# Softmax attention of a decoder layer: row maxima turned and loaded by groups of 8 heads, logits 15 heads behind the scores, two of a maximum's three parts made by GpSimd

## The chip, the cores and the metric

The kernel runs on one core of one Trainium2 chip. The metric is the device time of one execution in microseconds. Such an execution is the whole program: two decoder layers with their weights loaded from memory.

## What is computed

The reference chains six blocks, each followed by a layer norm over 128 features, on an input of 4 sequences of 256 tokens: a gated delta rule, a gated cross attention, a mixture of experts, a chunked linear attention, a softmax cross attention, and a gated feed-forward. The change lies in the fifth, the softmax attention with 16 heads of width 8:

```python
def _L1_xattn_ref(query, key, value, Wq, bq, Wk, bk, Wv, bv, Wo, bo):
    B, S = (4, 256); NUM_HEADS = 16; HEAD_DIM = 8
    Q = (query @ Wq + bq).reshape(b, -1, NUM_HEADS, HEAD_DIM).transpose(0, 2, 1, 3)
    K = (key @ Wk + bk) ...          # the same shape
    V = (value @ Wv + bv) ...
    scores = jnp.einsum('bhqd,bhkd->bhqk', Q, K) / jnp.sqrt(HEAD_DIM)
    attn = jax.nn.softmax(scores, axis=-1)
    out = jnp.einsum('bhqk,bhkd->bhqd', attn, V)
    return out.transpose(0, 2, 1, 3).reshape(b, -1, D_MODEL) @ Wo + bo
```

## The kernel before

The attention runs over 64 steps, one for each pair of a batch (4) and a head (16); a step handles 256 queries by 256 keys. Every step is computed twice on TensorE. The **score** pass (line 1582) puts queries on the partitions, so that VectorE can take the maximum of each query's row (`maxima`, line 1745). The **logit** pass (line 1610) computes the same product the other way round, with keys on the partitions. There a query's maximum has to be subtracted along a column, and this is done inside the matmul: queries and keys are held as bf16 parts on 48 rows, and three more rows of `Qt` hold the negated maximum, itself split into three bf16 parts, against rows of ones in `Kt`. ScalarE takes the exponential of the logits (line 1692), TensorE mixes the values with it (`mix`, line 1623), four heads at a time, and turns the results back to tokens (`to_tokens`, line 1635); VectorE divides by the sums (`normalise`, lines 1763 and 1764).

How a maximum gets from VectorE into `Qt`, for a whole batch of 16 heads at once: `turn_max` (line 1591, TensorE) transposes `mS` (128 queries by 32 columns) into a PSUM bank; `parts_of_max` (lines 1753 to 1758, VectorE) copies it out, casts it, subtracts, casts, subtracts and casts again; `load_max` (line 1811) issues six DMAs, three parts by two sides of 8 heads, of which each moves 16 rows of 128 values into a row of `Qt`. The SP queue issues them, but for the first batch, where ScalarE's queue takes one side. The logits of a batch wait for its six landings (`am_row`, in `logits_ready`).

The order is written out by hand, and every engine runs its own list in order. TensorE's list is one loop over t: in each round it issues the two halves of score s = t + AHEAD beside those of logits t, with AHEAD = 25, then `turn_max`, idle matmuls, `mix` and `to_tokens` where their steps come. The scores go round three PSUM banks and wait for the maximum three steps back; the logits go round two banks and wait for the exponential two steps back, or four banks once the scores are done with theirs (`WIDE`). Before the first logits there are 25 rounds of scores alone; after the last score, 25 rounds of logits alone. The idle matmuls (line 356) use data of no meaning.

The query rows of batches 1 to 3 are also loaded by DMA (`load_queries`, line 1803, 12 issues for a batch): batches 1 and 3 by the SP queue, ahead of and behind the first maxima, and batch 2 by ScalarE's, ahead of its share of the first maxima. GpSimd splits these queries into parts (lines 1709 and 1712) and ends with an addition (line 1724).

Of the kernel before, what the change touches and what calls it, by code (L numbers as in the profile page):

```python
# [14 lines left out]
BF16 = mybir.dt.bfloat16  # L15
I32 = mybir.dt.int32
U32 = mybir.dt.uint32
ALU = mybir.AluOpType
# [3 lines left out]
P = 128  # L22
D = 128
NB = 4
S = 256
# [59 lines left out]
def decoder(nc, x, ctx, xT_d, ctxT_d, consts, cbf, w, out):  # L85

    es = ExitStack()
    with es:
# [1363 lines left out]
        mS = sb("mS", [P, 2, 32])  # L1452
        mt = sb("mt", [32, 2, P])
        mb = sb("mb", [32, 2, 3, P], BF16)
# [17 lines left out]
        am_ps = sem("am_ps")  # L1472
        am_parts = sem("am_parts")
# [10 lines left out]
        AHEAD = 25  # L1484
# [3 lines left out]
        WIDE = 44  # L1488
# [64 lines left out]
        def pe_softmax(e):  # L1553
# [33 lines left out]
            def turn_max(b):  # L1587
                e.wait_ge(as_used, NSJ * (b + 1))
                if b >= 2:
                    e.wait_ge(ah_sb, 2 * (b - 2) + 1)  # L1590
                e.transpose(ps[0:32, 6, 0:P], mS[:, b % 2, :], K("ident")).then_inc(am_ps, 1)

            def logits_ready(t):

                b, h = divmod(t, AH)
                if t < WIDE + 2:
                    if t >= 2:
                        e.wait_ge(ap_sb, t - 1)
                elif t < WIDE + 4:
                    e.wait_ge(as_used, NB * NSJ)  # L1600
                else:
                    e.wait_ge(ap_sb, t - 3)
                if h == 0:
                    e.wait_ge(am_row[b % 2], 96 * (b // 2 + 1))
# [23 lines left out]
            def to_tokens(b, f):  # L1628

                e.wait_ge(ao_sb, b + 1)  # L1630
                if b or f:
                    e.wait_ge(ah_sb, 2 * b + f)
                e.wait_ge(am_parts, 3 * min(b + 2 + f, NB))
                for g in range(4):
                    m = e.transpose(ps[:, 6, g * P:(g + 1) * P], Ox[:, g * S + f * P:g * S + (f + 1) * P], K("ident"))
                m.then_inc(ac_ps, 1)


            for t in range(-AHEAD, NB * AH):
# [10 lines left out]
                if s % NSJ == 1 and 0 < s // NSJ <= NB:  # L1650
                    turn_max(s // NSJ - 1)
                if t < 0 and s > NSJ:
                    for i in range(4 if s == NSJ + 1 else 1):
                        idle_matmul(e, 3, 2 * S if s == NSJ + 1 else S)
                if t >= 0:
                    if t % 4 in (1, 2) and t > 4:
                        mix((t - 5) // 4, t % 4 - 1)
                    if s % NSJ in (14, 2) and t > AH:
                        to_tokens(t // AH - 1, int(s % NSJ == 2))
# [57 lines left out]
        def pool_queries(e):  # L1717
# [6 lines left out]
            e.tensor_tensor(xb[:, :, :], xN[:, :, :], abr[:, 1:2, :].broadcast_to([P, NT, D]), ALU.add).then_inc(pq_step, 1)  # L1724

        def dve_softmax(e):
# [12 lines left out]
            def maxima(s):  # L1739
                b, h = divmod(s, AH)  # L1740
                e.wait_ge(as_ps, s + 1)
                if h == 0 and b >= 2:
                    e.wait_ge(am_ps, b - 1)
                c = 16 * (h % 2) + h // 2 * 2
                e.tensor_reduce(mS[:, b % 2, c:c + 2], ps[:, SBANK[s % 3], :].rearrange("p (f k) -> p f k", f=HALVES),  # L1745
                                AX.X, ALU.max, negate=True).then_inc(as_used, 1)

            def parts_of_max(b):
                e.wait_ge(am_ps, b + 1)
                if b >= 2:  # L1750
                    e.wait_ge(am_row[b % 2], 96 * (b // 2))
                o = mb[:, b % 2]
                done(e.tensor_copy(mt[:, 0, :], ps[0:32, 6, 0:P]))
                for i in range(3):
                    e.tensor_copy(o[:, i, :], mt[:, min(i, 1), :]).then_inc(am_parts, 1)
                    if i < 2:
                        e.wait_ge(am_parts, 3 * b + i + 1)
                        done(e.tensor_tensor(mt[:, 1, :], mt[:, i, :], o[:, i, :], ALU.subtract))
# [8 lines left out]
            for b in range(NB):  # L1767
                for r in range(NSJ):
                    maxima(b * NSJ + r)
                    if r == 2 and b >= 3:  # L1770
                        normalise(b - 3, 1)
                    if r == NSJ - 2 and b >= 2:
                        normalise(b - 2, 0)
                parts_of_max(b)
            for b, f in ((NB - 3, 1), (NB - 2, 0), (NB - 2, 1), (NB - 1, 0), (NB - 1, 1)):
                normalise(b, f)
# [18 lines left out]
        def load_queries(e, b):  # L1795

            e.wait_ge(slot_clear, 3)
            for c, n in PAIRS_Q:
# [7 lines left out]
        def load_max(e, b, sides):  # L1806
            for c in range(3):
                e.wait_ge(am_parts, 3 * b + c + 1)
                for i in sides:
                    row = 64 * i + NR + c  # L1810
                    e.dma_start(Qt[b][row:row + 1, :, :].rearrange("o h (f t) -> o (h f) t", f=2),
                                mb[16 * i:16 * i + 16, b % 2, c, :]).then_inc(am_row[b % 2], 16)

        def sync_softmax(e):
# [3 lines left out]
            load_queries(e, 1)  # L1818
            load_max(e, 0, (0,))
            load_queries(e, 3)  # L1820
            for b in range(1, NB):
                load_max(e, b, (0, 1))
# [182 lines left out]
```

## Time and profile before

| what | us |
|---|---|
| median of three executions (lowest, highest) | 474.75 (473.38, 475.79) |
| the profiled execution: its own time / its span | 474.31 / 472.5 |
| TensorE matmul, VectorE, ScalarE, GpSimd busy | 336.2, 256.7, 152.4, 109.6 |
| first score of the attention starts at | 299.25 |
| first logits start at / last exponential starts at | 317.48 / 371.93 |

The span is the time from the first to the last instruction of the profiled execution; its own time has 1.8 us more around it. Times in the rows are microseconds from the span's start. In a row of the timeline stand the start, the duration, the engine, the line, the operation, what is written and read, how many instructions were merged, and in brackets how long the engine was idle before it and what ended that. SPq and ACTq are the issuing of DMAs on those queues; "x6" there lasts from the first issue's start to the last one's end.

### The profile page before, as it was taken

Reading aid. Unit: us, or ns where it says so; the run is one execution under the profiler, and the core shown is the slowest. Engines: PE = TensorE matmul, PEld = TensorE weight load, DVE = VectorE, ACT = ScalarE, POOL = GpSimd, SP = SyncE. Lnnn points to the kernel's source line nnn. Section 1 sums busy time; section 2 is a strip of 40 time slices with the busy share of each in tenths; the row PEclk is TensorE's granted clock in tenths of the full one; section 3 lists DMA queues with packets and bytes.
Section 4 is the critical chain, followed back from the end, with each engine's and each line's share of the span. In section 5 each row is a group of like instructions: output and inputs, shape, how many; then the busy total and the mean of one; then the engine's idle time right before and its main releaser. Section 6 shows DMA issues by size and latency. Waiting matters only on the chain.

```text
span 472.5 us, 8226 instructions
## 1 busy us (share of the span) xinstructions
PE 336.2 (71%) x3084; PEld 200.6 (42%) x3084; DVE 256.7 (54%) x830; ACT 152.4 (32%) x275; POOL 109.6 (23%) x139
## 2 busy tenths in 40 slices
PE   1950066647799381797488939798777779999992
PEld 0440044445587150486155636322223354444461
DVE  2489744377558962264475776988881164000005
ACT  4699011101354012253031011216677534211220
POOL 1039999000000006777900000800000000000000
PEclk9995555557599675799589968857999989999997
DMA  8998400050000101620420000210000000000001
GB/s 152 239 187 209 107 18 19 18 182 1 0 2 0 79 1 39 153 69 17 123 56 1 2 1 0 57 36 13 2 2 4 1 0 2 0 0 0 1 0 44
DMA packets 33494, 21.74 MB, mean 46 GB/s; under 512 B 7703, under 2 KB 30879, under 8 KB 33456
## 3 DMA queue, kind: packets, MB, share of 16 engines
q1 hardware_dynamic: 31024, 19.62, 17.4%
q0 software_dynamic: 928, 1.06, 0.8%
q10 hardware_dynamic: 1504, 0.55, 0.6%
q8 instruction: 25, 0.41, 0.4%
q14 instruction: 13, 0.11, 0.1%
HBM read 15.65 MB, written 4.60 MB: 43 GB/s over the span
## 4 chain that ended last, share of the span: by engine, by line
PE 56%; DVE 26%; issue 5%; DMA 4%; POOL 4%; ACT 3%; SPq 1%; DVEq 0%; POOLq 0%; ACTq 0%
PE ps L1866 12%; PE ps L356 4%; PE ps L1582 4%; PE ps L1623 3%; DVE work L410 3%; PE ps L579 3%; DVE mS L1745 3%; PE ps L375 2%; POOL y_tok L1029 2%; DVE S L560 2%; DVE ps L417 2%; PE ps L1259 2%; PE ps L609 2%; PE ps L915 2%; PE ps L598 2%
## 5 line engine op out<-in xcount | busy, mean ns | idle before, releaser
L356 PE MATMUL ps<-cb 128*128 128x256 bf16 (+1 forms) x165 | 37.0, 377 | 39.3 <-DMA xs_scr<-xNe,pos 12.0
L1866 PE MATMUL ps<-work,arena 128*128 128x512 f32 x128 | 55.1, 592 | 0.0
L356 PEld LDWEIGHTS ps<-cb 128*128 128x128 bf16 x165 | 18.7, 117 | 57.5 <-issue 18.7
L1745 DVE TENSOR_REDUCE mS<-ps 128x2 f32<-128x512 f32 x64 | 40.2, 680 | 4.3 <-PE ps L1582 4.1
L1692 ACT ACTIVATE work<-ps 128x512 f32<-128x512 f32 x64 | 35.9, 597 | 20.1 <-PE ps L1610 19.2
L1866 PEld LDWEIGHTS ps<-work,arena 128*128 128x128 f32 x128 | 24.3, 190 | 30.6 <-issue 30.6
L349 DVE TENSOR_TENSOR zN<-ps,xNe 128x512 f32<-128x512 f32 x4 | 2.8, 692 | 63.3 <-PE ps L1873 59.7
L384 ACT COPY xT<-ps 128x512 f32<-128x512 f32 x10 | 5.9, 585 | 78.1 <-PE ps L375 78.1
L1024 POOL DMA_INDIRECT xs_scr<-xNe,pos x8 | 7.9, 987 | 98.3 <-DVE pos L1133 96.2
L1890 ACT ACTIVATE work<-ps,fsc 128x512 f32<-128x512 f32 x16 | 10.3, 687 | 45.9 <-PE ps L1866 45.9
L591 PE MATMUL ps<-cst,zN 32*128 32x32 f32 x64 | 5.2, 406 | 27.7 <-ACT work L490 27.7
L1623 PE MATMUL ps<-work,arena 128*32 128x256 f32 x256 | 21.1, 406 | 3.1 <-ACT work L1692 3.1
L1029 POOL DMA_INDIRECT y_tok<-arena x21 | 20.5, 975 | 8.8 <-DVE arena L1160 4.5
L1097 ACT ACTIVATE work<-ps,arena 128x128 f32<-128x128 f32 x42 | 13.1, 363 | 26.0 <-PE ps L1066 26.0
L410 POOL TENSOR_TENSOR work<-arena,xb 128x480 f32<-128x480 f32 (+14 forms) x15 | 11.9, 795 | 28.7 <-DVEq L542 28.7
L1582 PE MATMUL ps<-work,arena 64*128 64x256 bf16 x64 | 16.5, 370 | 2.7 <-DVE mS L1745 1.7
L1709 POOL CAST work<-work 128x256 bf16<-128x256 f32 x9 | 3.5, 404 | 58.6 <-ACT work L1681 58.2
L410 DVE TENSOR_TENSOR work<-arena,ps 128x480 f32<-128x480 f32 (+14 forms) x30 | 16.6, 589 | 0.2 <-DVE ps L540 0.2
L1386 DVE TENSOR_TENSOR work<-ps,cst 128x512 f32<-128x512 f32 x16 | 11.0, 690 | 10.3 <-PE ps L1259 10.1
L591 PEld LDWEIGHTS ps<-cst,zN 32*128 32x128 f32 x64 | 4.1, 305 | 28.2 <-ACT work L490 27.8
L579 PE MATMUL ps<-work,cst 128*128 128x480 f32 (+14 forms) x60 | 15.8, 424 | 0.0
L1582 PE MATMUL ps<-w,arena 64*128 64x256 bf16 x64 | 11.4, 271 | 6.1 <-DVE mS L1745 4.9
(302 smaller groups left out, 750.0 us busy)
## 6 DMA issues: line engine op xcount, KB each, us to landing
w<-in_w SPq DMA_DIRECT2D x1, 1792.0 KB, 17.6
w<-in_w SPq DMA_DIRECT2D x2, 896.0 KB, 9.9
xs_scr<-zero SPq DMA_DIRECT2D x1, 1354.5 KB, 14.2
arena<-xs_scr SPq DMA_DIRECT2D x3, 451.5 KB, 4.9
arena<-in_h1T SPq DMA_DIRECT2D x1, 1024.0 KB, 5.7
arena<-in_h2T SPq DMA_DIRECT2D x1, 1024.0 KB, 7.8
work<-in_b SPq DMA_DIRECT2D x1, 896.0 KB, 4.4
k_scr<-work SPq DMA_DIRECT2D x8, 96.0 KB
```

What stands on the lines that cost most here:

```text
L356: e.matmul(ps[:, bank, 0:cols], ident_bf, cb[:, P:P + cols], start=True, stop=True)
L410: e.tensor_tensor(t4, pairs, rhs[a][:, :, :, s:s + 1].broadcast_to([P, NB, nj, n]), ALU.mult).then_inc(count, 1)
L579: e.matmul(ps[:, 2 + i % 4, 0:n], K("bones"), prod[:, lag % 2, h * n:(h + 1) * n], start=True, stop=True).then_inc(n_ps, 1)
L1029: e.indirect_dma_start(y_tok, bass.IndirectOffsetOnAxis(ap=xse[:, s, D:D + 1].bitcast(U32), axis=0), ys[:, s, :], None, bounds_check=T - 1 ...
L1097: i = e.activation(hT[:, s % 4, f * P:(f + 1) * P], ps[:, 2 + s % 2, f * P:(f + 1) * P], ACT.Gelu, bias=w1c[:, s % 4, FF + f:FF + f + 1])
L1386: e.tensor_tensor(blocks(CL, k % 8), blocks(ps, k % 4), K("causal")[:, 0:P].unsqueeze(1).unsqueeze(1).broadcast_to([P, 2, 2, P]), ALU.mult ...
L1582: m = e.matmul(ps[:, SBANK[s % 3], f * S:(f + 1) * S], Qt[b][q, h // 2, f * P:(f + 1) * P], Kt[b][q, h // 2, :], start=True, stop=True)
L1623: m = e.matmul(ps[32 * i:32 * i + 32, 4 + g // 2, (g % 2) * S:(g % 2 + 1) * S], Vx[:, 2 * b + f, 4 * g + i, :], Pb[:, (4 * u + i) % 8, f * ...
L1692: e.activation(Pb[:, t % 8, :], ps[:, lbank(t), :], ACT.Exp).then_inc(ap_sb, 1)
L1745: e.tensor_reduce(mS[:, b % 2, c:c + 2], ps[:, SBANK[s % 3], :].rearrange("p (f k) -> p f k", f=HALVES), AX.X, ALU.max, negate=True).then_ ...
L1866: i = e.matmul(ps[:, j % 8, :], wt[:, k, m * P:(m + 1) * P], src[:, blk, k, :], start=(k == 0), stop=(k == 3))
L1890: e.activation(dst[:, blk, m, :], ps[:, j % 8, :], ACT.Gelu, scale=fsc[:, 2 + layer, m:m + 1]).then_inc(gel_ok, 1)
```

## The change

Maxima now travel by groups of `GH` = 8 heads, so there are 8 transposes, 8 blocks of VectorE and 8 times six DMAs of 8 rows each. VectorE makes the first part straight from PSUM and what is left of it; GpSimd casts that, subtracts and casts again. The logits follow 15 heads behind the scores, and wait for rows at every eighth head. `WIDE` follows AHEAD. One idle matmul of 256 columns stands in each of the score rounds 3 to 14, where before there were four of 512 columns behind the first transpose and one of 256 in each of the rounds 18 to 24. The SP queue puts half of batch 3's query loads ahead of the first maxima and the rest between the first groups.

On the SP queue, after the key rows (`w<-k_scr`), the query rows (`arena<-work`) and the maxima's rows (`arena<-mb`) stand before the change in this order:

```order
L1791 DMA w<-k_scr 8x2048
L1803 DMA arena<-work 8x8x256 x12
L1811 DMA arena<-mb 1x16x128 x3
L1803 DMA arena<-work 8x8x256 x12
L1811 DMA arena<-mb 1x16x128 x18
L1913 DMA out_y<-xNe 128x4x128 x2
```

and after it:

```order
L1804 DMA w<-k_scr 8x2048
L1817 DMA arena<-work 8x8x256 x18
L1826 DMA arena<-mb 1x8x128 x3
L1817 DMA arena<-work 8x8x256 x4
L1826 DMA arena<-mb 1x8x128 x6
L1817 DMA arena<-work 8x8x256 x2
L1826 DMA arena<-mb 1x8x128 x36
L1931 DMA out_y<-xNe 128x4x128 x2
```

Six query loads have moved ahead of the first maxima, and 21 issues of maxima have become 45.

On VectorE, from the values' bias to the first maxima's parts, there stands before:

```order
L1733 TENSOR_TENSOR arena<-ps,abr 128x64x8 x2
L1745 TENSOR_REDUCE mS<-ps 128x2 x16
L1753 COPY mt<-ps 32x128
L1755 CAST mb<-mt 32x128
L1758 TENSOR_TENSOR mt<-mt,mb 32x128
L1755 CAST mb<-mt 32x128
L1758 TENSOR_TENSOR mt<-mt,mb 32x128
L1755 CAST mb<-mt 32x128
```

and after:

```order
L1750 TENSOR_TENSOR arena<-ps,abr 128x64x8 x2
L1763 TENSOR_REDUCE mS<-ps 128x2 x9
L1770 CAST mb<-ps 16x128
L1771 TENSOR_TENSOR mt<-ps,mb 16x128
L1763 TENSOR_REDUCE mS<-ps 128x2 x8
```

The block is two instructions instead of six, stands behind one more maximum than the group needs, and comes twice as often; the other four now run on GpSimd, as three, behind the addition that ended its list.

The diff, cut to its core:

```diff
-        AHEAD = 25
+        AHEAD = 15
+        GH = 8
+        NG = NB * AH // GH
...
-        WIDE = 44
+        WIDE = 52
...
-            def turn_max(b):
-                e.wait_ge(as_used, NSJ * (b + 1))
-                if b >= 2:
-                    e.wait_ge(ah_sb, 2 * (b - 2) + 1)
-                e.transpose(ps[0:32, 6, 0:P], mS[:, b % 2, :], K("ident")).then_inc(am_ps, 1)
+            def turn_max(g):
+                e.wait_ge(as_used, GH * (g + 1))
+                if g == 0:
+                    e.wait_ge(q0_sb, HP // 2)
+                if tokens["turned"]:
+                    e.wait_ge(ah_sb, tokens["turned"])
+                e.transpose(ps[0:16, 6, 0:P], mS[:, g % 2, :], K("ident")).then_inc(am_ps, 1)
+                tokens["maxima"] += 1
...
-                if h == 0:
-                    e.wait_ge(am_row[b % 2], 96 * (b // 2 + 1))
+                if t % GH == 0:
+                    g = t // GH
+                    e.wait_ge(am_row[g % 2], 96 * (g // 2 + 1))
...
-                e.wait_ge(am_parts, 3 * min(b + 2 + f, NB))
+                e.wait_ge(am_rest, tokens["maxima"])
+                tokens["turned"] += 1
...
-                if s % NSJ == 1 and 0 < s // NSJ <= NB:
-                    turn_max(s // NSJ - 1)
-                if t < 0 and s > NSJ:
-                    for i in range(4 if s == NSJ + 1 else 1):
-                        idle_matmul(e, 3, 2 * S if s == NSJ + 1 else S)
+                if s % GH == 1 and 0 < s // GH <= NG:
+                    turn_max(s // GH - 1)
+                if t < 0 and s > 2:
+                    idle_matmul(e, 3, S)
...
-                    if s % NSJ in (14, 2) and t > AH:
+                    if s % NSJ in (5, 13) and t > AH:
...
+            for g in range(NG):
+                e.wait_ge(am_rest, g + 1)
+                e.tensor_copy(mb[:, g % 2, 1, :], mt[:, g % 2, :]).then_inc(am_mid, 1)
+                e.wait_ge(am_mid, 2 * g + 1)
+                e.tensor_tensor(mt[:, g % 2, :], mt[:, g % 2, :], mb[:, g % 2, 1, :], ALU.subtract).then_inc(am_mid, 1)
+                e.wait_ge(am_mid, 2 * g + 2)
+                e.tensor_copy(mb[:, g % 2, 2, :], mt[:, g % 2, :]).then_inc(am_parts, 1)
...
-            def parts_of_max(b):
-                e.wait_ge(am_ps, b + 1)
-                if b >= 2:
-                    e.wait_ge(am_row[b % 2], 96 * (b // 2))
-                o = mb[:, b % 2]
-                done(e.tensor_copy(mt[:, 0, :], ps[0:32, 6, 0:P]))
-                for i in range(3):
-                    e.tensor_copy(o[:, i, :], mt[:, min(i, 1), :]).then_inc(am_parts, 1)
-                    if i < 2:
-                        e.wait_ge(am_parts, 3 * b + i + 1)
-                        done(e.tensor_tensor(mt[:, 1, :], mt[:, i, :], o[:, i, :], ALU.subtract))
+            def first_part_of_max(g):
+                e.wait_ge(am_ps, g + 1)
+                if g >= 2:
+                    e.wait_ge(am_row[g % 2], 96 * (g // 2))
+                done(e.tensor_copy(mb[:, g % 2, 0, :], ps[0:16, 6, 0:P]))
+                e.tensor_tensor(mt[:, g % 2, :], ps[0:16, 6, 0:P], mb[:, g % 2, 0, :], ALU.subtract).then_inc(am_rest, 1)
...
-            for b in range(NB):
-                for r in range(NSJ):
-                    maxima(b * NSJ + r)
-                    if r == 2 and b >= 3:
-                        normalise(b - 3, 1)
-                    if r == NSJ - 2 and b >= 2:
-                        normalise(b - 2, 0)
-                parts_of_max(b)
-            for b, f in ((NB - 3, 1), (NB - 2, 0), (NB - 2, 1), (NB - 1, 0), (NB - 1, 1)):
+            for s in range(NB * NSJ):
+                maxima(s)
+                b, r = divmod(s, NSJ)
+                if s % GH == 0 and s:
+                    first_part_of_max(s // GH - 1)
+                if r in (6, 14) and b >= 2:
+                    normalise(b - 2, int(r == 14))
+            first_part_of_max(NG - 1)
+            for b, f in ((NB - 2, 0), (NB - 2, 1), (NB - 1, 0), (NB - 1, 1)):
...
-        def load_max(e, b, sides):
-            for c in range(3):
-                e.wait_ge(am_parts, 3 * b + c + 1)
+        def load_max(e, g, sides=(0, 1)):
+            b, k = divmod(g, AH // GH)
+            for c, (ready, count) in enumerate(((am_rest, g + 1), (am_mid, 2 * g + 1), (am_parts, g + 1))):
+                e.wait_ge(ready, count)
                 for i in sides:
                     row = 64 * i + NR + c
-                    e.dma_start(Qt[b][row:row + 1, :, :].rearrange("o h (f t) -> o (h f) t", f=2),
-                                mb[16 * i:16 * i + 16, b % 2, c, :]).then_inc(am_row[b % 2], 16)
+                    e.dma_start(Qt[b][row:row + 1, 4 * k:4 * k + 4, :].rearrange("o h (f t) -> o (h f) t", f=2),
+                                mb[8 * i:8 * i + 8, g % 2, c, :]).then_inc(am_row[g % 2], 16)
 
         def sync_softmax(e):
             e.wait_ge(slot_clear, 2)
             for b in range(NB):
                 load_keys(e, b)
             load_queries(e, 1)
+            load_queries(e, 3, (0,))
             load_max(e, 0, (0,))
-            load_queries(e, 3)
-            for b in range(1, NB):
-                load_max(e, b, (0, 1))
+            load_queries(e, 3, (1,))
+            load_max(e, 1)
+            load_queries(e, 3, (2,))
+            for g in range(2, NG):
+                load_max(e, g)
```

## Rows read from the trace of the kernel before

**Rows 1.** Stage: length; busy PE, PEld, DVE, ACT, POOL (instructions); granted clock; DMA.

```profile
317.50:353.90 36.40, 28.81 (x322) 10.07 (x321) 29.70 (x60) 24.74 (x43) 0.00 (x0) 0.91 0.03 8
```

**Rows 2.** Timeline of TensorE: first transpose, idle matmuls, first logits.

```profile
309.38 0.39 PE L1591 MATMUL ps<-cst,mS 128*32 128x128 f32 x1
309.57 1.91 PE L356 MATMUL ps<-cb 128*128 128x512 bf16 x4
...
317.48 0.39 PE L1610 MATMUL ps<-arena,work 64*128 64x256 bf16 x1
```

**Rows 3.** Timeline of VectorE: the first batch's maxima and the start of their parts.

```profile
299.67 9.65 DVE L1745 TENSOR_REDUCE mS<-ps 128x2 f32<-128x512 f32 x16 [0.48 <-PE ps L1582]
309.81 0.28 DVE L1753 COPY mt<-ps 32x128 f32<-32x128 f32 x1 [0.49 <-PE ps L1591]
310.12 0.21 DVE L1755 CAST mb<-mt 32x128 bf16<-32x128 f32 x1
310.37 0.28 DVE L1758 TENSOR_TENSOR mt<-mt,mb 32x128 f32<-32x128 f32 x1
```

**Rows 4.** Timeline of the two DMA-issuing queues up to the first logits.

```profile
295.70 8.14 SPq L1803 DMA_DIRECT2D arena<-work  x12
310.37 1.85 SPq L1811 DMA_DIRECT2D arena<-mb  x3
...
300.61 8.02 ACTq L1803 DMA_DIRECT2D arena<-work  x11
310.37 2.13 ACTq L1811 DMA_DIRECT2D arena<-mb  x3
```

**Rows 5.** SP: later row loads; line 1811: ns min/median/max of an issue; landing.

```profile
325.31 3.73 SPq L1811 DMA_DIRECT2D arena<-mb  x6
...
354.01 4.52 SPq L1811 DMA_DIRECT2D arena<-mb  x6
...
L1811 SPq DMA_DIRECT2D arena<-mb x21: 502/589/1441, 310.4 to 357.9; - x21
...
DMA to landing us min/median/max: 1.6/1.7/2.9
```

**Rows 6.** Timeline of GpSimd: the end of its splitting of queries, and its last addition.

```profile
302.08 0.40 POOL L1709 CAST work<-work 128x256 bf16<-128x256 f32 x1
302.56 0.67 POOL L1712 TENSOR_TENSOR work<-work 128x256 f32<-128x256 f32 x1
...
303.65 2.17 POOL L1724 TENSOR_TENSOR xb<-xNe,abr 128x1024 f32<-128x1024 f32 x1
```

**Rows 7.** Timeline of TensorE at full clock: the starts of three rounds in a row.

```profile
330.05 0.28 PE L1582 MATMUL ps<-w,arena 64*128 64x256 bf16 x1
...
330.94 0.28 PE L1582 MATMUL ps<-w,arena 64*128 64x256 bf16 x1
...
331.21 0.27 PE L1582 MATMUL ps<-w,arena 64*128 64x256 bf16 x1
```

**Rows 8.** Timeline of TensorE at half clock: two mixes, one round apart.

```profile
321.32 1.08 PE L1623 MATMUL ps<-work,arena 128*32 128x256 f32 x8
...
322.87 1.08 PE L1623 MATMUL ps<-work,arena 128*32 128x256 f32 x8
```

**Rows 9.** Timeline of ScalarE: exponentials 55 to 57, and the last, 63.

```profile
366.27 1.57 ACT L1692 ACTIVATE work<-ps 128x512 f32<-128x512 f32 x3 [0.29 <-PE ps L1610]
...
371.93 0.60 ACT L1692 ACTIVATE work<-ps 128x512 f32<-128x512 f32 x1 [0.29 <-PE ps L1610]
```

**Rows 10.** Stages as in rows 1, cut where the granted clock changes.

```profile
303.50:323.90 20.40, 19.63 (x92) 5.01 (x92) 17.64 (x32) 5.14 (x8) 2.32 (x2) 0.50 0.20 39
323.90:380.00 56.10, 42.95 (x481) 17.87 (x477) 30.08 (x72) 36.85 (x63) 0.00 (x0) 1.00 0.01 3
```

**Rows 11.** DMA queues, 299 to 374 us: instruction packets, MB, share.

```profile
q8 instruction: 5, 0.08, 0.5%
```

**Rows 12.** The same, 352 to 360 us.

```profile
q8 instruction: 1, 0.02, 1.0%
```

More of the change, by code:

```diff
@@ L1451, in decoder @@
         Ox = work[:, 8 * T:9 * T]
-        mS = sb("mS", [P, 2, 32])
-        mt = sb("mt", [32, 2, P])
-        mb = sb("mb", [32, 2, 3, P], BF16)
+        mS = sb("mS", [P, 2, 16])
+        mt = sb("mt", [16, 2, P])
+        mb = sb("mb", [16, 2, 3, P], BF16)
         bq8 = sb("bq8", [P, 1])
@@ L1472, in decoder @@
         am_ps = sem("am_ps")
+        am_rest = sem("am_rest")
+        am_mid = sem("am_mid")
         am_parts = sem("am_parts")
@@ L1585, in score @@
                     m.then_inc(as_ps, 1)
-            def turn_max(b):
-                e.wait_ge(as_used, NSJ * (b + 1))
-                if b >= 2:
-                    e.wait_ge(ah_sb, 2 * (b - 2) + 1)
-                e.transpose(ps[0:32, 6, 0:P], mS[:, b % 2, :], K("ident")).then_inc(am_ps, 1)
+            def turn_max(g):
[6 more added lines that the diff above has]
+                tokens["maxima"] += 1
+            tokens = {"turned": 0, "maxima": 0}
             def logits_ready(t):
@@ L1657, in pe_softmax @@
                         mix((t - 5) // 4, t % 4 - 1)
-                    if s % NSJ in (14, 2) and t > AH:
-                        to_tokens(t // AH - 1, int(s % NSJ == 2))
+                    if s % NSJ in (5, 13) and t > AH:
+                        to_tokens(t // AH - 1, int(s % NSJ == 13))
             mix(NB * AH // 4 - 1, 0)
@@ L1741, in maxima @@
                 e.wait_ge(as_ps, s + 1)
[L1742 to L1745, printed above, removed]
-                                AX.X, ALU.max, negate=True).then_inc(as_used, 1)
-            def parts_of_max(b):
-                e.wait_ge(am_ps, b + 1)
-                if b >= 2:
-                    e.wait_ge(am_row[b % 2], 96 * (b // 2))
-                o = mb[:, b % 2]
-                done(e.tensor_copy(mt[:, 0, :], ps[0:32, 6, 0:P]))
-                for i in range(3):
-                    e.tensor_copy(o[:, i, :], mt[:, min(i, 1), :]).then_inc(am_parts, 1)
-                    if i < 2:
-                        e.wait_ge(am_parts, 3 * b + i + 1)
-                        done(e.tensor_tensor(mt[:, 1, :], mt[:, i, :], o[:, i, :], ALU.subtract))
+                g = s // GH
+                if s % GH == 0 and g >= 2:
+                    e.wait_ge(am_ps, g - 1)
+                c = 8 * (h % 2) + h % GH // 2 * 2
+                e.tensor_reduce(mS[:, g % 2, c:c + 2], ps[:, SBANK[s % 3], :].rearrange("p (f k) -> p f k", f=HALVES),
+                                AX.X, ALU.max, negate=True).then_inc(as_used, 1)
+            def first_part_of_max(g):
[4 more added lines that the diff above has]
+                e.tensor_tensor(mt[:, g % 2, :], ps[0:16, 6, 0:P], mb[:, g % 2, 0, :], ALU.subtract).then_inc(am_rest, 1)
             def normalise(b, f):
@@ L1793, in load_keys, with load_queries @@
                     row += n * AD
-        def load_queries(e, b):
+        def load_queries(e, b, parts=(0, 1, 2)):
             e.wait_ge(slot_clear, 3)
-            for c, n in PAIRS_Q:
+            for c in parts:
+                n = PAIRS_Q[c][1]
                 e.wait_ge(qp_ok[1], parts_so_far(b) + c + 1)
```

## The prediction, made before the changed kernel ran

> **What bounds the kernel now.** I read the stages first. Between the first logits and the last score (317.5 to 353.9 us) no engine is full: TensorE is busy 28.81 of 36.40, VectorE 29.70, ScalarE 24.74 [rows 1]. The engines hand work round in a ring of few banks, so this stage is paced by hand-overs, not by one engine. Before it scores run alone, after it logits alone. So three pieces make up the attention: scores alone, both, logits alone. The logits begin at 317.48 [rows 2], the last exponential at 371.93 [rows 9]: 54.4 us for 64 rounds.
>
> Second, what releases the first logits. The first 16 maxima end 9.65 us after 299.67 [rows 3], the transpose starts at 309.38 [rows 2], and the row loads leave both queues from 310.37 to about 312.5 [rows 4]. With a landing of 1.7 [rows 5] they are there by 314.2, three us before round 25 asks for them. So today's row loads are hidden, here and in the later batches, where a transpose comes 8 rounds ahead of its logits (batch 1: turned in round 8, needed in round 16).
>
> Third, the clock. TensorE is granted half speed, 1.2 GHz, from 303.5 to 323.9 and full speed, 2.4 GHz, until 380 [rows 10]. It rises just after the first two mixes [rows 8].
>
> **The change, part by part.** The whole change lies between 299 and 372 us. What comes before is the same, and what comes after too, only shifted.
>
> *Start of the logits.* They now need eight heads. Maxima come every 0.60 us (9.65 / 16) [rows 3], so the eighth is ready near 304.5 and the ninth, behind which VectorE's new block stands, near 305.1. The block is a cast and a subtraction, 0.28 each by the copy from PSUM and the subtraction, 0.6 with the gap [rows 3]: first part and remainder are there near 305.8. GpSimd is free at 303.65 + 2.17 = 305.8 as well [rows 6]; its cast, subtraction and cast cost at most 0.40 + 0.67 + 0.40 = 1.5 for twice the columns [rows 6], so all parts exist near 307.3. Then the queues decide. SP has 12 query loads until 303.84 and six more at 8.14 / 12 = 0.68, so until 307.9; its three row loads end near 309.8. ScalarE's query loads end at 308.63; its three row loads took 2.13 [rows 4], the last starting some 1.5 after the first, at 310.2, and landing 1.7 to 2 later. **First logits at 312.0** (bounds 311.5 and 313), 5.5 earlier. TensorE, at round 15 by 309 or 310, waits two or three us for them. The idle matmuls lie in this slack: one of 256 columns is about half of 1.91 / 4 = 0.48 [rows 2], and twelve of them only shorten the wait. Without the wait they would cost at most 12 x 0.4 = 5 us.
>
> *A group of eight rounds.* This is the new wait. Group g+1 is turned in round 8g+2, and its logits stand in round 8g+8, only six rounds later. Everything in TensorE's list behind that wait stops, the scores too, and with them VectorE; only the exponentials already fed go on. From one group's first logits to the next: three rounds up to the transpose, 0.27 + 0.89 + 0.27 [rows 7] and a little wait for the first exponential, 1.5; the transpose until VectorE begins, 309.38 to 309.81, 0.4 [rows 2, 3]; the block, 0.6; a hand-over to SP, 0.05; six issues on SP alone, 3.73 / 6 = 0.62 each [rows 5], so 3.15 to the start of the last; its landing, 1.7 [rows 5]. **Sum 7.4 us a group.** GpSimd's 1.5 lies beside the first four issues (2.5) and costs nothing; were SP's issues free, it would stand on the path. The bounds: an issue of 0.50 and a landing of 1.6 give 6.7, which is under the pace of the rest; a burst as at 354.01 (4.52, and a landing of up to 2.9) gives 8.2 to 9.4.
>
> What the rest needs for eight rounds: from 323.9, where round 7 begins, to the last exponential at 371.93 [rows 9] are 56 rounds in 48.0 us, 0.86 each, 6.9 for eight. That holds the old blocks of VectorE, about 1.7 each; the new ones are shorter but twice as many, so I leave it. 6.9 is under 7.4: each group waits about 0.5 us for its rows.
>
> *The sum.* Seven groups lie between the first logits and those of round 56: 7 x 7.4 = 51.8. The first two run at least partly at half clock, where a round with a mix takes 1.55 instead of 0.89 [rows 7, 8]; half-clock rounds and transposes ahead of the mixes add about 0.8 in all. The last eight rounds take, from row to row, what exponential 56 to 63 take now, 366.8 to 371.93 [rows 9], and 0.45 ahead of it for its logits, 0.28 [rows 7], and the hand-overs: 5.6. So the last exponential starts at 312.0 + 51.8 + 0.8 + 5.6 = 370.2, 1.7 earlier than now.
>
> Against that stand disturbed bursts. Of the four bursts of row loads one took 0.8 longer, and in its stretch lies one instruction packet [rows 12]; there are five of these in 75 us [rows 11]. Today the slack hides such a burst. In the new form loads are in flight 4.9 of each 7.4 us, so of the 3.5 packets in 52 us about 2.3 fall on them: 1.8 us. The net is +0.1. VectorE's four blocks of six instructions against eight of two, a saving of 2 us of its time, is inside the group's sum, and so are normalise and to_tokens, which are only moved to rounds without a transpose.
>
> The profiled execution took 474.31, so the sum gives 474.4 on it. The median of the runs is 474.75, 0.44 above that execution. I take **474.5**.
>
> The ranking of issue against landing matters here, since rows 5 show 3.73 for six issues and 1.7 for a landing. The Trainium skill ("DMA: Bandwidth & Descriptors", section "Issuing engines are not separate DMA queues") says that the time a sequencer needs to start a DMA is usually small beside the DMA itself. The trace does not agree for rows of this size. By that rule the chain would lose most of its 3.15 and the first rival below would hold.
>
> **The rivals.**
>
> *The loads are hidden after all.* Moving 8 rows and not 16 might make an issue and a landing shorter, and if the chain falls under 6.9 the groups run at the pace of the rest. Then there is no wait for 7 x 0.5 = 3.5 us and no disturbance to pay: 474.4 - 3.5 - 1.8 + 0.8 (some bursts still show) = 469.9, and with half of it 472. For it: the shortest of the 21 issues was 0.50 [rows 5]. Against it: query loads with many more pieces cost 0.68 on the same queue, hardly more than the row loads' 0.62 [rows 4, 5], so an issue seems to have a price of its own.
>
> *The clock falls during the waits* (slower). TensorE now stands still before every eighth round. If that brings it back to 1.2 GHz, or keeps it there after the first mixes, a group takes four rounds at +0.66 [rows 7, 8], and with its plain rounds and turns about 2.5 us more. It decides from one such group beyond the first two; two of them give 479.4, one 476.9. Against it: between 323.9 and 380 TensorE stood still for 13.2 of 56.1 us [rows 10], and kept full speed. The Trainium skill ("TensorE: Matmul & The Clock Gate", section "A second HAM failure mode: psum-queue depth-cycling") tells of kernels in which short stops between groups of matmuls made the clock swing. Rows 10 do not show that at this density, so its chance is small.
>
> *The chain is longer than its parts* (slower): each hand-over through GpSimd and SP 0.3 later than here, or every second group disturbed. 7 x 0.3 = 2.1 and one burst more give 477.3.
>
> *The change doesn't do what it says*: the idle matmuls from round 3 on hold full speed from the start. The half-clock term of 0.8 goes; the chain paces the groups all the same, 473.7, which lies in the forecast.
>
> **How the numbers follow.** Forecast (loads late by about half a us a group, 472.4 to 476.7): 0.60. Loads hidden, 469.5 to 472.3: 0.18. Clock low for further groups, 476.9 to 480: 0.10. Longer chain, 476.7 to 479: 0.12. A measurement of this kernel can tell about 0.5%, 2.4 us, from no change, so faster is under 472.35 and slower is over 477.1. Faster: 0.18 from the second case and 0.03 from the forecast's edge, 0.21. Slower: 0.08 of the clock, 0.08 of the chain and 0.03 of the edge, 0.19. Same: 0.60. The range 471.0 to 477.8 leaves out about one in ten at each end.
>
> **What would show it.** Right: logits from about 312; starts of rounds 8, 16, ..., 56 spaced 7.4 to 7.8, each released by a DMA at the new load_max line; last exponential within 2 us of 371.9 at the same place. Wrong: groups spaced at 7 or less with no wait for rows; a granted clock of 0.5 after 325; GpSimd's last part later than SP's fourth issue; or a queue that is still busy with query loads when a group's parts are ready.

## The result, and the profile after

The changed kernel took 481.71 us (median of four executions, 480.12 to 487.32) against 474.06 of the kernel before beside it (470.86 to 475.79): 1.016 times, 95% interval 1.012 to 1.020. It is slower by some 7.5 us, where 474.5 and no difference were forecast. The profile shown here is of a later run of the same kernel, unaltered: 481.05 (479.40 to 482.42), 1.019 times (1.014 to 1.023), its span 478.3. The first run's profiled execution, 487.32, was in a slower state, and the ratio leaves it out.

> The changed kernel again, unaltered, for a second profile. Theory A (each group of eight rounds waits for its rows, and in these waits TensorE's granted clock falls to half): 479 to 483 us, group starts 7.8 to 9 us apart, the granted clock at half for 15 us or more between the start of the second group and the last exponential. Theory B (the row chain alone is the loss, the half clock in the first profile was chance): 479 to 483 us, groups evenly about 7.8 apart and full clock from the first mixes on.

TensorE's timeline after, with the first score, the starts of the groups 0, 1, 2, 4 and 6, which are all that DMAs release, one transpose, and the last logits. The number in brackets is the time it had stood still:

```profile
298.23 0.61 PE L1586 MATMUL ps<-work,arena 64*128 64x256 bf16 x6 [0.29 <-DVE arena L1750]
...
312.76 0.37 PE L1586 MATMUL ps<-work,arena 64*128 64x256 bf16 x1 [4.52 <-DMA arena<-mb]
...
321.03 0.37 PE L1586 MATMUL ps<-work,arena 64*128 64x256 bf16 x1 [0.90 <-DMA arena<-mb]
...
329.89 0.27 PE L1586 MATMUL ps<-work,arena 64*128 64x256 bf16 x1 [1.79 <-DMA arena<-mb]
...
347.12 0.27 PE L1586 MATMUL ps<-w,arena 64*128 64x256 bf16 x1 [1.49 <-DMA arena<-mb]
...
348.63 0.28 PE L1597 MATMUL ps<-cst,mS 128*16 128x128 f32 x1
...
363.47 0.27 PE L1586 MATMUL ps<-w,arena 64*128 64x256 bf16 x1 [2.42 <-DMA arena<-mb]
```

Before, no matmul of this stage waited for a DMA. Now TensorE stops five times for its rows, 11.1 us in all. And the clock, which rose once before [rows 10], falls again twice. Stages after, as in rows 10 (each stretch begins some 0.7 us ahead of the clock's change, so that 0.96 and 0.55 stand for full and half):

```profile
323.90:330.60 6.70, 4.32 (x57) 1.67 (x60) 4.70 (x9) 3.53 (x7) 0.98 (x3) 0.96 0.01 2
330.60:337.50 6.90, 6.14 (x53) 1.57 (x45) 4.82 (x9) 4.61 (x8) 0.98 (x3) 0.55 0.02 4
337.50:364.80 27.30, 19.61 (x235) 8.23 (x231) 20.00 (x40) 16.07 (x28) 2.93 (x9) 0.99 0.02 3
364.80:371.60 6.80, 5.73 (x39) 1.75 (x37) 0.56 (x2) 3.99 (x7) 0.98 (x3) 0.55 0.01 3
```

Each of the two stretches at about half clock begins within 2 us of the end of a stop: of 1.79 us until 329.89, and of 2.42 until 363.47.

ScalarE's timeline after, as in rows 9: the first exponentials, and number 55 to the last.

```profile
313.41 1.08 ACT L1702 ACTIVATE work<-ps 128x512 f32<-128x512 f32 x2 [2.12 <-PE ps L1620]
...
372.29 2.24 ACT L1702 ACTIVATE work<-ps 128x512 f32<-128x512 f32 x4 [2.00 <-PE ps L1620]
374.83 2.24 ACT L1702 ACTIVATE work<-ps 128x512 f32<-128x512 f32 x4 [0.29 <-PE ps L1620]
377.95 0.60 ACT L1702 ACTIVATE work<-ps 128x512 f32<-128x512 f32 x1 [0.88 <-PE ps L1620]
```

From the first score (298.23) to the last exponential (377.95) are 79.7 us; before it was 371.93 - 299.25 = 72.7 [rows 9]. These 7.0 are the whole difference: what follows the last exponential takes 100.3 after and 100.5 before, and the first score comes 1.0 earlier, so the span grows by 5.8. Against the sum of the prediction (all times from the first score; exponential 56 is the second of the four from 372.29, near 372.8):

| term | predicted | after |
|---|---|---|
| first exponential | 12.75 + 0.45 = 13.2 | 15.2 |
| seven groups, disturbances included | 51.8 + 0.8 + 1.8 = 54.4 | 59.4 |
| exponential 56 to the last | 5.6 - 0.45 = 5.15 | 5.15 |
| last exponential | 72.75 | 79.7 |

The chain of waits after, from a transpose to the group that it releases, shows where a group's time goes (start, us, what):

```profile
323.62 0.33 PE ps L1597
323.95 0.02 issue
323.97 0.29 DVE mb L1770
324.26 0.02 issue
324.29 0.29 DVE mt L1771
324.57 0.02 issue
324.59 0.68 SPq L1826
325.27 0.04 issue
325.31 0.67 SPq L1826
325.99 0.04 issue
326.03 0.63 SPq L1826
326.67 0.04 issue
326.71 0.64 SPq L1826
327.35 0.04 issue
327.39 0.64 SPq L1826
328.03 0.04 issue
328.07 1.68 DMA arena<-mb
329.75 0.14 issue
329.89 0.27 PE ps L1586
```

The order is the forecast's: transpose, VectorE, five issues, the landing that counts from the start of the sixth. GpSimd is not in it. 0.35 to the block, 0.62 for it, 3.48 for the issues, 1.68 for the landing and 0.14 until TensorE starts make 6.27. With 1.51 from the group's start to the transpose (347.12 to 348.63) an undisturbed group at full clock takes 7.8; the shortest here, 347.12 to 354.79, took 7.67. Its end is a near tie: the sixth issue starts at 352.97, so that with a landing of 1.68 the rows come at 354.65, 0.14 ahead of TensorE's start as above, while a maximum ends at 354.70. From exponential to exponential the seven groups took 8.27, 8.65, 9.07, 8.15, 7.67, 8.68 and 8.87. Groups 3 and 7, whose starts no DMA releases, come at the end of the half-clock stretches: there TensorE's own work was as late as the rows, or later.

The same view ahead of the first logits:

```profile
308.55 0.70 ACTq L1826
309.25 0.04 issue
309.29 3.33 DMA arena<-mb
312.62 0.14 issue
312.76 0.37 PE ps L1586
```

The last of ScalarE's row loads takes 3.33 to land, twice the 1.68.

And ahead of group 6, from the third issue on:

```profile
358.59 0.63 SPq L1826
359.22 0.37 issue
...
360.97 2.36 DMA arena<-mb
```

This burst of loads is a disturbed one, as the prediction foresaw: a gap of 0.37 between two issues and a landing of 2.36 make it some 1.0 us longer than that of group 2. The stop of 2.42 ahead of the second half-clock stretch is partly this.

### The profile page after: what moved, and what is told of

Read it like the earlier page. It is cut to its first block, busy times and chain, and to the rows that moved or that the text cites. A ratio compares the mean times of both kernels' runs of the same rounds, so it can differ in the third digit from the quotient of the medians.

```text
span 485.5 us, 8299 instructions
## 1 busy us (share of the span) xinstructions
PE 341.7 (70%) x3089; PEld 202.1 (42%) x3089; DVE 256.1 (53%) x822; ACT 153.1 (32%) x275; POOL 117.3 (24%) x163
## 4 chain that ended last, share of the span: by engine, by line
PE 52%; DVE 24%; DMA 6%; issue 5%; SPq 4%; ACT 3%; POOL 3%; ACTq 2%; DVEq 0%; POOLq 0%
PE ps L1884 11%; PE ps L1633 4%; DVE work L410 3%; PE ps L579 3%; PE ps L356 2%; PE ps L375 2%; DVE ps L417 2%; SPq L1826 2%; DMA arena<-mb 2%; PE ps L1259 2%; ACTq L1817 2%; PE ps L1586 2%; DVE S L560 2%; PE ps L915 2%; PE ps L1076 2%
## 5 line engine op out<-in xcount | busy, mean ns | idle before, releaser
L356 PE MATMUL ps<-cb 128*128 128x256 bf16 (+1 forms) x166 | 35.8, 362 | 39.9 <-DMA xs_scr<-xNe,pos 11.9
L1763 DVE TENSOR_REDUCE mS<-ps 128x2 f32<-128x512 f32 x64 | 41.2, 680 | 18.9 <-PE ps L1586 18.8
L1633 PE MATMUL ps<-work,arena 128*32 128x256 f32 x256 | 27.1, 508 | 1.2 <-ACT work L1702 1.2
L1586 PE MATMUL ps<-work,arena 64*128 64x256 bf16 x64 | 14.6, 335 | 9.7 <-DMA arena<-mb 6.7
L1586 PE MATMUL ps<-w,arena 64*128 64x256 bf16 x64 | 13.0, 304 | 8.1 <-DMA arena<-mb 4.7
L1076 PE MATMUL ps<-w,work 128*128 x84 | 14.8, 299 | 1.4 <-issue 1.2
```

The costliest lines, as they stand in the source:

```text
L356: e.matmul(ps[:, bank, 0:cols], ident_bf, cb[:, P:P + cols], start=True, stop=True)
L1076: m = e.matmul(ps[:, 6 + s % 2, 0:D], hT[:, s % 4, f * P:(f + 1) * P], w2[:, f, bass.ds(k, 1), :].rearrange("p o d -> p (o d)"), start=(f ...
L1586: m = e.matmul(ps[:, SBANK[s % 3], f * S:(f + 1) * S], Qt[b][q, h // 2, f * P:(f + 1) * P], Kt[b][q, h // 2, :], start=True, stop=True)
L1633: m = e.matmul(ps[32 * i:32 * i + 32, 4 + g // 2, (g % 2) * S:(g % 2 + 1) * S], Vx[:, 2 * b + f, 4 * g + i, :], Pb[:, (4 * u + i) % 8, f * ...
L1763: e.tensor_reduce(mS[:, g % 2, c:c + 2], ps[:, SBANK[s % 3], :].rearrange("p (f k) -> p f k", f=HALVES), AX.X, ALU.max, negate=True).then_ ...
```

## The experiments

The theory after the first result: rows that arrive late at every group, by a chain of which five issues on one queue are the largest part, and a clock that falls in the waits; besides, a first group that lands late. Its rivals: the chain alone, without the clock; the late first group alone; GpSimd's hand-over; more row loads that cost by themselves; a lag of 15 that is wrong even without waits. All edits are made to the changed kernel unless said otherwise. The kernels ran in three sets; the kernel before had a median of 473.54 in the first (the changed kernel again, and the first three below), 472.91 in the second (the next four) and 473.88 in the third (the last four).

**Without row loads after the first group.** The loads of groups 1 to 7 and the waits for them are left out, so the maxima aren't subtracted there.

```diff
-                if t % GH == 0:
+                if t == 0:
...
-            load_max(e, 1)
             load_queries(e, 3, (2,))
-            for g in range(2, NG):
-                load_max(e, g)
```

> The changed kernel without the row loads of groups 1 to 7 and without the waits for them: the logits of these groups are taken without their maxima subtracted. All work on VectorE, GpSimd and TensorE stays. Theory A: 470 to 473 us, groups 6.5 to 7 apart, full clock from the first mixes to the end. Theory B: 470 to 474 us as well, but stretches at half clock stay. Theory C (only the late first group costs): no gain, 479 to 482 us.

471.77 us (470.92 to 476.18), 1.000 times before (0.996 to 1.003), 9.3 under the changed kernel. Groups of 6.4 to 7.4, last exponential 69.5 after the first score. One window of it (columns as in rows 1):

```profile
322.40:369.00 46.60, 37.16 (x442) 14.43 (x440) 31.30 (x65) 33.61 (x58) 5.87 (x18) 1.00 0.01 2
```

The clock never falls. So everything that is lost against the kernel before comes from the rows of the groups 1 to 7 and the waits for them; the lag of 15 as such loses nothing, even with the late first group (first exponential at 15.2), which this run still has. It does not win much either.

**Idle matmuls in the waits.** Four idle matmuls of 512 columns stand at the end of each round ahead of a row wait, so that TensorE works while the rows travel.

```diff
+                    if t % GH == GH - 1 and t < NB * AH - 1:
+                        e.wait_ge(ap_sb, t)
+                        for i in range(4):
+                            idle_matmul(e, lbank(t + 1), 2 * S)
```

> The changed kernel with four idle matmuls of 512 columns at the end of every eighth logit round, ahead of the wait for rows, into the bank that the next logits overwrite. The waits stay. Theory A: the clock holds at full through the groups, groups 7.7 to 8 apart, 475 to 478 us. Theory B: the waits cost the same, 480 to 483 us, and where the rows are there already the idle matmuls add up to 0.9 us a group.

477.75 us (474.32 to 480.01), 1.009 times (1.006 to 1.013), 3.3 under the changed kernel although TensorE has more to do. Its stages:

```profile
303.90:321.30 17.40, 12.67 (x70) 3.59 (x70) 10.33 (x19) 5.87 (x9) 2.71 (x7) 0.50 0.27 35
321.30:375.50 54.20, 43.05 (x468) 16.72 (x472) 32.37 (x65) 34.01 (x59) 5.87 (x18) 1.00 0.02 4
```

After the first rise the clock stays up, and the groups still take 7.75 to 8.7: together 56.8, against 59.4. This parts the two: about 2.6 us of the stage is the clock, the rest the chain and its disturbances. Of the 2.6, 0.6 lie in the first two groups, where the clock in this run also rose 3 us sooner after the first score; some 2.0 belong to the two falls.

**A lag of 23.** AHEAD is 23 and WIDE 44, and normalise and to_tokens move with it; a transpose then comes 14 rounds ahead of its logits.

```diff
-        AHEAD = 15
+        AHEAD = 23
...
-        WIDE = 52
+        WIDE = 44
```

> The changed kernel with the logits 23 heads behind the scores in place of 15 (the steps of to_tokens and normalise moved along, four banks from step 46); groups of 8 and GpSimd's part stay. A group then has 14 rounds from its transpose to its logits and not six. Theory A and B: no wait for rows and no fall of the clock inside, 472 to 476 us, as before the change. Theory C: 478 or more, since the groups would not matter.

473.71 us (471.37 to 475.04), 1.000 times (0.997 to 1.004). No matmul waits for rows, and the clock rises once, at 323.4; a window that begins just ahead of it:

```profile
322.00:370.00 48.00, 38.12 (x443) 14.62 (x437) 27.62 (x57) 35.11 (x61) 4.90 (x15) 0.99 0.02 3
```

As many row loads as in the changed kernel, on the same queue, then cost nothing: it is their place, not their number.

**The first group's rows first.** SP issues all six behind batch 1's queries, and batch 3's queries come later; ScalarE's queue keeps only queries.

```diff
             load_queries(e, 2)
-            load_max(e, 0, (1,))
...
-            load_queries(e, 3, (0,))
-            load_max(e, 0, (0,))
-            load_queries(e, 3, (1,))
+            load_max(e, 0)
+            load_queries(e, 3, (0,))
             load_max(e, 1)
+            load_queries(e, 3, (1,))
+            load_max(e, 2)
             load_queries(e, 3, (2,))
-            for g in range(2, NG):
+            for g in range(3, NG):
```

> The first group's six row loads are issued by SP right behind batch 1's query loads; ScalarE's queue keeps only its queries, and batch 3's query loads stand behind the rows of groups 0, 1 and 2. Nothing else differs from the changed kernel. Theory A (of the +7 us of the attention, 2 are a first group whose rows stand behind queries, the other 5 are the chain of each later group and the falling clock): the first exponential comes 2 us earlier after the first score, at about 13 instead of 15.2, the groups keep their 8.2 to 9, and the median comes to 478 to 479.5. Theory B (the first group's rows cost nothing in the end, since the chain of the second group starts from the scores and not from the first logits): first exponential earlier, but the later ones at the same place, 480 to 481. Theory C (the late start is the main cause): 475 or less.

478.20 us (476.15 to 480.30), 1.013 times (1.008 to 1.018), 2.9 under the changed kernel. Its chain of waits ahead of the first logits:

```profile
306.57 0.68 SPq L1825
307.24 0.04 issue
307.29 1.68 DMA arena<-mb
308.97 0.14 issue
309.10 0.37 PE ps L1586
```

The landing is 1.68 again (that the rows left ScalarE's queue and that six of SP's query loads now stand behind them are not parted here), and the first exponential comes 12.9 after the first score, not 15.2. The groups keep their 8.1 to 9.2. So the late first group was worth its 2 to 3 us, and no more.

**Row loads on two queues.** From group 1 on, ScalarE's queue issues three of the six, one behind each of the exponentials 3, 4 and 5 of the group before.

```diff
+                if t % GH in (3, 4, 5) and t // GH + 1 < NG:
+                    load_max(e, t // GH + 1, (1,), (t % GH - 3,))
...
-            for g in range(2, NG):
-                load_max(e, g)
+            for g in range(2, NG):
+                load_max(e, g, (0,))
```

> From the second group on, three of the six row loads of a group are issued by ScalarE's queue, behind the exponentials 3, 4 and 5 of the group before, and three by SP. Nothing else differs from the changed kernel. Theory A (the issues on one queue are the largest term of a group's chain, 3.3 of 7.7 us, and the wait they leave makes the clock fall): the chain loses about 1.7 to 2 us, falls under the 6.9 that the rest needs, the groups come at 7 to 7.4, no half clock after the first two groups, and the median is 472 to 475. Theory B (the landing of the rows sets the wait and the issues are small beside it, or ScalarE's exponentials are held up by as much as SP is relieved): groups stay at 7.7 or more and the median at 478 to 482.

473.74 us, the median of ten executions. Nine spread from 465.31 to 478.81, all under the changed kernel's shortest (479.40), and one took 692.57, for which no trace was kept. The ratio of 0.991 to before (0.987 to 0.995) rests on the four shortest; by the median, against 472.91, the two are alike. The median is 7.3 under the changed kernel. In the profiled execution the groups take 6.8 to 8.1, 51.4 together, and after 325.8 the clock is full:

```profile
325.80:372.00 46.20, 35.72 (x425) 13.91 (x425) 29.69 (x60) 33.07 (x56) 5.28 (x17) 1.00 0.02 3
```

SP now needs 2.0 to 2.3 for its three issues, not 4.04 to 4.47 for six. This is the term that set the chain. Not all of it came back: in one group the landing took 3.37, with one of the instruction packets of rows 11 and 12 in its stretch, and TensorE waited 1.46.

**GpSimd's part on VectorE.** The three instructions go back to VectorE, behind its block.

```diff
-            for g in range(NG):
-                e.wait_ge(am_rest, g + 1)
-                e.tensor_copy(mb[:, g % 2, 1, :], mt[:, g % 2, :]).then_inc(am_mid, 1)
...
                 e.tensor_tensor(mt[:, g % 2, :], ps[0:16, 6, 0:P], mb[:, g % 2, 0, :], ALU.subtract).then_inc(am_rest, 1)
+                e.wait_ge(am_rest, g + 1)
+                e.tensor_copy(mb[:, g % 2, 1, :], mt[:, g % 2, :]).then_inc(am_mid, 1)
...
```

> The three instructions that make a maximum's second and third part run on VectorE again, right behind its block, and not on GpSimd; the rest is the changed kernel. Theory A (GpSimd's 1.1 us lies beside SP's first issues and costs nothing): the chain keeps its length; VectorE has some 0.9 us more to do in each group, of which it has the time while TensorE waits for rows; 480 to 482.5. Theory B (the hand-over through GpSimd delays SP's later issues): groups shorter by 0.3 or more each, 477 to 479.

481.04 us (477.88 to 483.25), 1.016 times (1.010 to 1.021): the changed kernel's time. In the profiled execution, the longest (483.25), the groups at full clock took 7.6 to 8.0, as long as the changed kernel's shortest (7.67). There the clock stayed full from 329.3 to 366.9, and the groups add up to 56.6 only; then it was at half until beyond the last exponential, and what follows took 104.3 and not 100.3. GpSimd's share neither costs nor gains anything that these runs can tell.

**A lag of 21, the first rows first, no idle matmuls.** AHEAD 21, WIDE 46, normalise and to_tokens moved along, the queues as in the run with the first rows first, and:

```diff
-                if t < 0 and s > 2:
-                    idle_matmul(e, 3, S)
```

> Groups of 8 heads and GpSimd's parts stay; the logits lie 21 heads behind the scores (two rounds ahead of the kernel before's 25 less the first group's rows, 12 rounds from a transpose to its logits), the first group's six rows go ahead of batch 3's queries on SP, and the idle matmuls of the score rounds are left out. Theory A (what the lag of 15 costs is the wait for rows and the clock that falls in it; with a slack of six more rounds the rows are hidden, and what is left of the change, two thirds of VectorE's blocks gone, gains a little): no wait on the rows after the first group, groups of 7 us, half clock once, 469 to 472.5. Theory B (a shorter lag gains nothing since the ring of scores, maxima, logits and exponentials sets the time at any lag without waits): 472.5 to 474.5. Theory C (more row loads cost by themselves, wherever they stand): 476 or more.

466.72 us (465.04 to 467.02), 0.987 times before (0.983 to 0.990): faster than both kernels, and than any of the three expectations. Its two stages:

```profile
302.10:319.20 17.10, 15.41 (x83) 3.66 (x83) 15.68 (x30) 5.46 (x8) 6.13 (x13) 0.50 0.19 41
319.20:365.50 46.30, 37.40 (x437) 14.27 (x435) 28.33 (x58) 34.78 (x60) 4.90 (x15) 1.00 0.03 8
```

No matmul waits for rows. The first exponential comes 13.6 after the first score (18.9 before), the groups take 6.3 to 7.3, the last exponential is at 65.9. Three runs took this apart.

**The same with the idle matmuls put back.**

```diff
+                if t < 0 and s > 2:
+                    idle_matmul(e, 3, S)
```

> The version with a lag of 21 and the first group's rows ahead (last exponential 65.94 us after the first score, median 466.72), with the twelve idle matmuls of 256 columns in the score rounds 3 to 14 put back; nothing else differs from that version. With the lag of 15 these idle matmuls lay in a wait for rows; with the lag of 21 there is no such wait behind them. Theory A (they then stand on TensorE's path at half clock): the first exponential comes 3 to 5 us later than 13.62, and the median is 469.5 to 472. Theory B (VectorE's maxima set the pace of the score rounds, and the idle matmuls fill TensorE's gaps): 466 to 467.5.

469.12 us (467.52 to 470.80), 0.991 times (0.987 to 0.994). First exponential at 17.1. Where no wait covers them, the twelve delay the first exponential by 3.5 us and the whole by about 2.

**The kernel before without its idle matmuls in this stage.**

```diff
-                if t < 0 and s > NSJ:
-                    for i in range(4 if s == NSJ + 1 else 1):
-                        idle_matmul(e, 3, 2 * S if s == NSJ + 1 else S)
```

> The kernel before, with the idle matmuls of its score rounds left out (four of 512 columns behind the first transpose, seven of 256 in the rounds 18 to 24); nothing of the change. Theory A (the version with the lag of 21 gains by its shorter lag, its fewer blocks on VectorE and its hidden rows): the idle matmuls are worth 2 us here at most, first exponential 17 to 19 us after the first score, median 471 to 474. Theory B (that version gains because the idle matmuls are gone): first exponential near 15, median 467 to 469.

472.07 us (471.46 to 473.46), 0.996 times (0.995 to 0.998). So of the 6.2 that the version with the lag of 21 gains, leaving out idle matmuls gives some 1.8 by itself. The other 4.4 come with its shorter lag, its hidden rows and its smaller blocks on VectorE, which weren't taken apart.

**The changed kernel without its idle matmuls**, by the edit shown above for the lag of 21.

> The changed kernel with its twelve idle matmuls of the score rounds left out, and nothing else. Theory A (they lie in the wait for the first group's rows): first exponential at 15 us after the first score as with them, groups of 8 to 9 us, median 479 to 482; more of the stage may fall to half clock, which would add up to 2 us. Theory B (they cost time, as much as in the version with the lag of 21): first exponential 2 us earlier or more, median 476 to 478.

480.04 us (476.92 to 483.67), 1.013 times (1.008 to 1.018). First exponential at 15.2 as with them: under the wait for the first rows they were free.

**A lag of 15 with everything mended**: two queues, the first rows first, no idle matmuls.

> The changed kernel's lag of 15, with the first group's six rows ahead of batch 3's queries on SP, with three of the six row loads of every later group on ScalarE's queue, and without the idle matmuls. Theory A (waits for rows by the issues of one queue and the late first group are all that is wrong with the lag of 15): first exponential near 13, groups of 7 to 7.3 as with two queues, last exponential near 68 to 70 us after the first score, median 468 to 471; a lag of 21 (466.72) still is a little better, since a disturbed load shows here and not there. Theory B (the waits still bring the clock down in a group or two): 472 or more.

471.59 us (468.22 to 476.47), 0.994 times (0.991 to 0.996, by the seven shortest): between the two expectations. First exponential at 12.7; but its nine executions spread over 8 us, where those of the lag of 21 spread over 2. The profiled one is among the longest (475.98), so what makes the common ones isn't shown. A lag of 15 can be mended to somewhat under the kernel before; it stays behind the lag of 21.

## Why the prediction was wrong, point by point

- **What bounds the stage.** Right that the ring of hand-overs sets 6.9 for eight rounds: without row waits the groups took 7.0 on average.
- **Start of the logits, 312.0.** Wrong by 2 us. The issue of the last row load was placed well (11.0 after the first score, 11.06 measured); its "landing 1.7 to 2 later" was 3.33. The landing in rows 5 comes from loads with no query loads right ahead of them. These stood right behind twelve query loads on ScalarE's queue and eighteen on SP's. With all six on SP's, 2.4 us behind the last of twelve query loads, the last landed in 1.68.
- **A group of eight rounds, 7.4.** The order of the chain was right, two terms were small: five issues take 3.48, not 3.15, and 0.14 until TensorE starts wasn't counted. Moving 8 rows instead of 16 made an issue longer (0.63 at least, against a median of 0.59 [rows 5]), not shorter as the first rival had it. So a longer chain, a rival with 0.12, came too, but by its issues and not by the hand-overs through GpSimd that it named. With 7.75, between the 7.8 of this sum and the 7.67 of the shortest group, seven groups take 2.4 us more than with 7.4.
- **The clock falls during the waits, 0.10.** This step failed outright: the forecast's sum holds nothing for it, the rival held, and two further stretches at half clock are what it needed. Its price for one or two groups, 2.5 each, was too high for this place: filling the waits gave back 3.3 us in all. The reason against it was wrong in kind. Rows 10 show that TensorE stood still for 13.2 of 56.1 us and kept full speed, but these were many short stops in a ring, the longest of 1.09; the new waits at full clock are single stops of 1.5 to 2.4 us. The Trainium skill ("TensorE: Matmul & The Clock Gate", section "A second HAM failure mode: psum-queue depth-cycling") tells of a kernel whose clock swings because TensorE often idles briefly between groups of matmuls. The trace after agrees on the swing (0.96, 0.55, 0.99, 0.55 in a row), but not on brief idling as its cause: the short stops of rows 10 kept full clock, and here a longer one stood ahead of each fall.
- **Disturbances, 1.8, and the first half-clock groups, 0.8.** Together 2.6. The run with filled waits, where the clock falls no further, leaves about that much: 56.8 less seven times 7.75 is 2.6, of it 0.8 in the first two groups and 1.7 in the other five. So both sizes held in that run.
- **Issue against landing.** The issues weighed as much as the prediction said. The Trainium skill ("DMA: Bandwidth & Descriptors", section "Issuing engines are not separate DMA queues") holds the time to start a DMA to be usually small beside the DMA; here one issue takes 0.64 of the 1.68 from its start to its landing, and five in a row take 3.48. A second issuing queue was worth 7.3 us, together with the clock that then no longer fell.
- **GpSimd costs nothing; the idle matmuls lie in slack; exponential 56 to the last.** All three held: 481.04 with the parts on VectorE, 480.04 without the idle matmuls, 5.15 as forecast. The worth of the idle matmuls without the wait, "at most 5", was about 2.

So three terms missed to the same side: 2.0 at the start, some 2.4 in the chain, some 2.6 in the clock. Any one of them alone gives 477.1 at most, within the stated range. The prediction held late rows (0.5 a group) and a falling clock for cases that exclude each other, while the first brings on the second. Of its signs of being right, rows released groups 1, 2, 4 and 6 but not all seven; a granted clock of 0.5 after 325, which it named as a sign of being wrong, came.

## What to carry to other kernels

A hand-over by DMA that is only just late costs more than its lateness: TensorE stops, and what follows can run at half clock. Count the rounds between the step that makes the data and the one that needs it, and keep them above the whole chain (here 6.3 us against six rounds of 0.86, where twelve rounds hid it with no loss). Small loads of one queue are paced by their issues, and where loads stand right behind others on their queue, a landing time read without such neighbours need not hold (3.33 here against 1.68).

## What was not expected of the hardware

- An issue of 8 rows of 128 values took 0.63 to 0.72 us on either queue, but for one of 1.07, one of 16 rows a median of 0.59 and at best 0.50 [rows 5]. Why half the data takes longer wasn't tried.
- The last row load behind the query loads landed in 3.33, against 1.68 without them. With two queues one took 3.37 as well; there it was in flight together with an instruction packet.
- Of TensorE's stops for rows at full clock, those of 1.79 and 2.42 us stood ahead of a half-clock stretch; one of 1.49 in the same execution, and one of 1.46 with two queues, did not. The other traces look alike: every stop for rows of 1.71 to 2.72 at full clock, nine in all, had half clock within 2 us behind its end, and those of 1.28 to 1.49 had not. But a stop of 1.31 for an exponential, behind the last score, had it in two runs (the first rows first; GpSimd's part on VectorE) and not in the run with two queues. So the length of a single stop does not settle it, and the cause stays open.
